# Two heads in 32 rows of the attention output, and a projection over half the blocks

## The edit

The values of heads h and h + 4 stand together with 16 ones between them (values, ones, values). A head of the first half is weighted with the first 32 of these 48 columns, one of the second half with the last 32, so that the blocks of one half have values in the upper 16 rows of each 32 and those of the other half in the lower 16. The table that spreads the denominators is zero where denominators stand, and after the scaling VectorE adds the two blocks; the projection has two blocks instead of four, and its weights have no rows of zeros. The denominators are moved in two transfers. The steps of all lists stay in their order.

```diff
-            p_w = sb("p_w", [P, 4, D])
+            p_w = sb("p_w", [P, CT, D])
...
-            v = [sb(f"v{i}", [P, 2, 3, HEADS, 2 * HS]) for i in range(2)]
+            v = [sb(f"v{i}", [P, 2, 3, HEADS // 2, 3 * HS]) for i in range(2)]
...
                 for part in range(2):
-                    made(pool.affine_select(out=pick_f[:].rearrange("p g (j d) -> p g j d", j=4),
-                                            in_=pick_f[:].rearrange("p g (j d) -> p g j d", j=4),
-                                            compare_op=ALU.not_equal, fill=1.0, base=HEADS * part,
-                                            pattern=[[1, 4], [4, 4], [0, 2 * HS]], channel_multiplier=-1))
+                    for h in range(2):
+                        for c in range(CT):
+                            a = pick_f[:, 2 * c + h].rearrange("p (j s d) -> p j s d", j=4, s=2)[:, :, h]
+                            made(pool.affine_select(out=a, in_=a, compare_op=ALU.not_equal, fill=1.0,
+                                                    base=HEADS * part + HT * h + c, pattern=[[2, 4], [0, HS]],
+                                                    channel_multiplier=-1))
...
-                        act.activation(v[n % 2][first:last, b, kt, :, 0:HS],
-                                       work[b][first:last, col:col + D].rearrange("p (h d) -> p h d", h=HEADS),
+                        act.activation(v[n % 2][first:last, b, kt].rearrange("p h (s d) -> p s h d", s=3)[:, 0:3:2],
+                                       work[b][first:last, col:col + D].rearrange("p (s h d) -> p s h d", s=2, d=HS),
                                        ACT.Copy).then_inc(v_made, 1)
...
-                        act.activation(u[n % 2][:, 2 * ct + j, :], heads_out[j][:, 0:NP], ACT.Copy).then_inc(u_made, 1)
+                        act.activation(u[n % 2][:, CT * j + ct, :], heads_out[j][:, 0:NP], ACT.Copy).then_inc(u_made, 1)
...
-                    act.dma_start(den[:], u[n % 2][HS:P:2 * HS, :, :]).then_inc(den_moved, 16)
+                    rows = HEADS * DEN_CUT // 2
+                    act.dma_start(den[0:rows, :], u[n % 2][HS:P:2 * HS, 0:CT, :]).then_inc(den_moved, 16)
+                    act.dma_start(den[rows:2 * rows, :], u[n % 2][0:P:2 * HS, CT:2 * CT, :]).then_inc(den_moved, 16)
...
-                    dve.wait_ge(den_moved, n * 16 + 16)
+                    dve.wait_ge(den_moved, n * 32 + 32)
...
                         dve.wait_ge(spread_done, n * 4 + g + 1)
-                        dve.tensor_tensor(u[n % 2][:, g, :], u[n % 2][:, g, :], work[g % 2][:, 0:NP], ALU.mult).then_inc(attn_made, 1)
+                        at = u[n % 2][:, CT * (g % 2) + g // 2, :]
+                        dve.tensor_tensor(at, at, work[g % 2][:, 0:NP], ALU.mult).then_inc(attn_made, 1)
+                        if g % 2:
+                            both = u[n % 2][:, g // 2, :]
+                            dve.wait_ge(attn_made, n * 4 + g + 1)
+                            dve.tensor_tensor(both, both, at, ALU.add).then_inc(heads_joined, 1)
...
-                        pe.wait_ge(attn_made, n * 4 + 4)
+                        pe.wait_ge(heads_joined, n * 2 + 2)
...
-                    last = products(o, [(one_rows[:, :], p_bias[:])] + [(u[n % 2][:, g, sl], p_w[:, g, :]) for g in range(4)])
+                    last = products(o, [(one_rows[:, :], p_bias[:])] + [(u[n % 2][:, c, sl], p_w[:, c, :]) for c in range(CT)])
...
-                                             values_at[:, b, kt, HT * ct + 4 * half + j, :],
+                                             values_at[:, b, kt, 4 * ct + j, HS * half:HS * half + 2 * HS],
...
-    wp_t = np.zeros((heads, 2 * hs, D), w_proj.dtype)
-    wp_t[:, :hs, :] = w_proj.T.reshape(heads, hs, D)
+    wp_t = w_proj.T.reshape(2, 2, 4, hs, D).transpose(0, 2, 1, 3, 4)
+    wv_t = w_qkv[2 * D:].T.reshape(D, 2, 2, 4 * hs).transpose(0, 2, 1, 3)
```

More of the change, by code:

```diff
@@ L274, in audio_tower @@
             attn_made = sem("attn_made")
+            heads_joined = sem("heads_joined")
             proj_done = sem("proj_done")
@@ L364, in later_setup @@
                     sp.dma_start(p_w[:], wp_t.rearrange("(c p) n -> p c n", p=P)).then_inc(setup_moved, 16)
-                    sp.wait_ge(pool_setup, 24)
+                    sp.wait_ge(pool_setup, 30)
                     sp.dma_start(table_dram.rearrange("(p n) w -> p (n w)", p=96).bitcast(I32),
@@ L578, in take_v @@
                     if n == 0:
-                        act.wait_ge(pool_setup, 24)
+                        act.wait_ge(pool_setup, 30)
                     act.wait_ge(v_done, n * 2 + b + 1)
@@ L719, in constants @@
                     dve.memset(seen_b[:], 0.0).then_inc(dve_setup, 1)
-                    dve.wait_ge(pool_setup, 24)
+                    dve.wait_ge(pool_setup, 30)
                     dve.tensor_copy(before[:], before_f[:]).then_inc(dve_setup, 1)
@@ L1017, in turn_x @@
                     if n == 0:
-                        pe.wait_ge(pool_setup, 24)
+                        pe.wait_ge(pool_setup, 30)
                     pe.wait_ge(xn_made, n + 1)
@@ L1451 @@
     w_proj = np.asarray(L0_attn_w_proj)
-    heads, hs = 16, D // 16
-    wp_t = np.zeros((heads, 2 * hs, D), w_proj.dtype)
-    wp_t[:, :hs, :] = w_proj.T.reshape(heads, hs, D)
+    hs = D // 16
+    wp_t = w_proj.T.reshape(2, 2, 4, hs, D).transpose(0, 2, 1, 3, 4)
+    wv_t = w_qkv[2 * D:].T.reshape(D, 2, 2, 4 * hs).transpose(0, 2, 1, 3)
     given = {
@@ L1462 @@
         "wqk_t": np.ascontiguousarray(w_qkv[:2 * D].T),
-        "wv_t": np.ascontiguousarray(w_qkv[2 * D:].T),
-        "wp_t": wp_t.reshape(heads * 2 * hs, D),
+        "wv_t": wv_t.reshape(D, D),
+        "wp_t": wp_t.reshape(D, D),
         "b_proj": np.asarray(L0_attn_b_proj).reshape(1, D),
```

## The computation

```python
q, k, v = ...                                   # layernorm(h) @ w_qkv.T, 16 heads of 16
p = jax.nn.softplus(scores); p = p * p          # scores = q @ k.T * hs ** -0.5
p = p * causal
attn = p / (jnp.sum(p, axis=-1, keepdims=True) + 1e-09)
out = jnp.einsum('bhqk,bhkd->bhqd', attn, v)
out = jnp.transpose(out, (0, 2, 1, 3)).reshape(b, t, c)
return jnp.einsum('btc,oc->bto', out, w_proj) + b_proj
```

## Baseline

| | |
|---|---|
| time, median of 3 runs | 1151.63 us (1150.85 to 1154.7) |
| profiled execution | 1148.59 us, span 1146.6 us |
| TensorE (PE) busy | 1012.9 us, 88% |
| VectorE (DVE) busy | 740.3 us, 65% |
| ScalarE (ACT) busy | 598.3 us, 52% |
| GpSimd (POOL) busy | 406.5 us, 35% |

### Its profile

How to read it: one execution, slowest core, us unless ns; L and a number is a source line. 1 busy time by engine, 2 the same in 40 slices (tenths; PEclk the granted TensorE clock), 3 DMA queues, 4 the chain that set the end, 5 groups by cost and what they waited for, 6 DMA issues and landing times. The chain is left out here.

```text
span 1146.6 us, 26167 instructions
## 1 busy us (share of the span) xinstructions
PE 1012.9 (88%) x10624; PEld 900.5 (79%) x10624; DVE 740.3 (65%) x1930; ACT 598.3 (52%) x1062; POOL 406.5 (35%) x540
## 2 busy tenths in 40 slices
PE   2589999999999999999999985209999999999996
PEld 2577888888888888888888864108999999999996
DVE  4488788788987988788898863214453454444541
ACT  2297768667866866776886760104242242241330
POOL 5000004314313323322432343663555445545514
PEclk9799999899998999899999995558999999999999
DMA  7111221311212222121221113130133245234312
GB/s 171 45 44 29 51 63 39 76 38 44 72 45 54 54 56 59 39 74 41 51 64 27 21 24 101 23 91 15 18 116 109 31 109 117 41 111 83 75 18 34
DMA packets 78152, 68.04 MB, mean 59 GB/s; under 512 B 34607, under 2 KB 72920, under 8 KB 77872
## 3 DMA queue, kind: packets, MB, share of 16 engines
q1 hardware_dynamic: 59024, 53.13, 16.5%
q0 software_dynamic: 17408, 12.85, 8.2%
q10 hardware_dynamic: 1600, 0.38, 0.2%
HBM read 36.93 MB, written 20.01 MB: 50 GB/s over the span
## 5 line engine op out<-in xcount | busy, mean ns | idle before, releaser
L1269 POOL DMA_INDIRECT out<-y,lists x64 | 115.7, 1808 | 145.8 <-DVE y L1353 136.7
L1310 ACT ACTIVATE hh<-inner 128x468 fp32r<-128x468 f32 x128 | 71.9, 561 | 172.1 <-PE inner L1401 172.1
L502 POOL DMA_INDIRECT table<-entry,place_i x96 | 137.9, 1436 | 50.1 <-issue 36.5
L1415 PE MATMUL rows<-w2l,hh 128*117 128x256 f32 x512 | 143.7, 281 | 0.0
L592 ACT ACTIVATE probs_all<-score 128x744 f32<-128x744 f32 x128 | 100.7, 788 | 80.9 <-PE score L1120 43.1
L1344 DVE SCALAR_TENSOR_TENSOR hl<-inner,hh 128x468 fp32r<-128x468 f32 x128 | 82.6, 645 | 87.4 <-ACT hh L1310 87.4
L1115 PE MATMUL score<-qm,kh 32*128 32x116 f32 (+2 forms) x1536 | 132.7, 276 | 6.7 <-DVE probs_all L844 4.0
L844 DVE SCALAR_TENSOR_TENSOR probs_all<-score,probs_all 128x744 f32<-128x744 f32 x128 | 118.8, 929 | 25.7 <-ACT probs_all L597 22.0
L1115 PEld LDWEIGHTS score<-qm,kh 32*128 32x128 f32 (+1 forms) x1536 | 102.3, 171 | 28.3 <-DVE probs_all L844 14.2
L473 POOL TENSOR_TENSOR seen<-seen,hot_b 124x8 f32<-124x8 f32 x48 | 9.9, 206 | 316.4 <-DVE hot_b L925 313.9
L986 PE MATMUL work<-mel_wa,xa 120*124 120x256 f32 (+1 forms) x384 | 96.9, 292 | 22.2 <-DMA xb<-xa 22.2
(11 more groups left out here) (180 smaller groups left out, 2693.1 us busy)
## 6 DMA issues: line engine op xcount, KB each, us to landing
probs_all<-in_w_in SPq DMA_DIRECT2D x8, 1024.0 KB, 5.4
xraw<-in_w_out SPq DMA_DIRECT2D x8, 1024.0 KB, 8.9
out<-h SPq DMA_DIRECT2D x16, 372.0 KB
tokens<-xn SPq DMA_DIRECT2D x16, 372.0 KB
xa<-xa SPq DMA_DIRECT2D x16, 310.6 KB
xb<-xa SPq DMA_DIRECT2D x16, 310.6 KB
xraw<-in_x SPq DMA_DIRECT2D x16, 233.8 KB, 4.9
xraw<-in_x SPq DMA_DIRECT2D x16, 232.5 KB, 5.5
```

What stands on the lines that cost most here:

```text
L502: pool.indirect_dma_start(out=table_dram[:, :], out_offset=bass.IndirectOffsetOnAxis(ap=place_i[:T, c, k:k + 1], axis=0), in_=entry[:T, c, ...
L1269: pool.indirect_dma_start(out=out[:, :], out_offset=bass.IndirectOffsetOnAxis(ap=lists_sb[b][:S, s, 0:1].bitcast(U32), axis=0), in_=y[:S, ...
L1310: act.activation(hh[a][:, t, :], inner[t % 4][:, 0:HALF], ACT.Relu).then_inc(inner_hi, 1)
L1415: last = pe.matmul(rows[s % 2][:S, 0:D], h_[:, t, at:at + S], w_[b][:, t, :], start=(k == 0), stop=(k == 3 * ITILES - 1))
```

## Forecast, written ahead of the run

The prediction took TensorE to bound the kernel where the change acts. Removing 41 us of products gave 1110 us at best; 10 us lost in waits and nothing for the start made 1120 us, range 1108 to 1138.

## Timing with the edit

Run time went up by 0.68%.

The changed kernel took 1157.51 us (median of 18 runs, 1151.62 to 1164.19), the kernel before 1150.84 us (18 runs, 1142.07 to 1154.7): a ratio of 1.0068, 95% interval 1.0045 to 1.0091. It is slower by 0.7%. The profiled execution has a span of 1157.2 us, 10.6 us more than before: of the kernel before a run faster than its median was profiled (1148.59 us), of the changed one a slower one (1158.91), so that the traces set the two somewhat further apart than the medians do. The clock granted to TensorE over a whole run was 0.899 to 0.910 in the 18 runs of the changed kernel, and 0.923 to 0.938 in 13 further runs of the kernel before.

What follows compares the result with a forecast made beforehand.

Steps and rivals of the forecast that it cites:

- What bounds the kernel: From 110 to 400 us, TensorE was taken as the bound: busy 282.26 of 290 us, VectorE 245.09, ScalarE 211.25.
- The work removed, 41 us: Projection on TensorE: six products fewer in each of 16 pairs, at 0.43 us each, save 41 us.
- The size of a product, 0.43 us: Projection: one product costs between 0.39 and 0.47 us of TensorE's time, taken as 0.43.
- all of that lies on TensorE's own line: Projection: the whole 41 us saved counts as TensorE time, the upper end of the gain, 1110 us.
- The additions: VectorE, after the scaling: two additions, at most 0.53 us each, 1.1 us a pair, on an engine not the bound.
- a quarter of the gain, 10 us over all pairs, lost in waits: TensorE's next scores wait on VectorE's queries and clamps behind the additions: a quarter of the gain, 10 us, lost.
- the sum: Whole kernel: 41 us less work gives 1110 us, 10 us lost in waits, nothing for the start: 1120 us.
- The start, the second transfer, the layout: Start: six more small GpSimd selections, priced nothing; ScalarE: one more transfer, about 0.56 us; no separate layout term.
- The way to the other side: VectorE's fixed order becomes the bound: over 1.5 us per addition, 3 us a pair, about 1158 us; chance of slower 0.04.

Runs made afterwards that it cites:

- the six kernels: The kernel before, the changed kernel, and four made from the changed one: 1126.36 us, 1168.36 us, 1143.09 us and 1154.35 us.

## Looking back

### Why the prediction was wrong

**The main cause.** The change takes 2.6 us of work a pair from TensorE, and in the steady pairs of the profiled executions the time of a pair rises by 0.71 us, from 40.80 to 41.51. Three things undo the gain: the first tile's part of it turns into a wait, two additions a pair on VectorE hold up data that TensorE needs, and TensorE, thinner in work and with more waits, is granted the full clock (2.4 GHz) for less of the time. With the additions left out (and with them half the heads from the output) the kernel took 1126.36 us instead of 1157.51. With the first tile of each pair back at four blocks, which is more work, it took 1143.09 us, and all of that gain is clock.

Worked out a pair from the six kernels: 1.80 us of the 2.6 are won when nothing else is added (39.77 to 37.97 us at full clock with the additions left out, four blocks against two); the other 0.8 are not won even there. The additions give back 1.00 (37.97 to 38.97), the new layout of the values and the second transfer 0.12 (39.65 to 39.77), and the clock 1.39: time at half clock (1.2 GHz) makes a pair longer by 41.51 - 38.97 = 2.54 us after and by 40.80 - 39.65 = 1.15 before. -1.80 + 1.00 + 0.12 + 1.39 = +0.71. Of the clock's 1.39, 0.96 are there only with the additions (without them half clock costs 39.55 - 37.97 = 1.58 us a pair), so the additions cost 1.96 us a pair in all, 31 us over 16 pairs. Pairs at full clock agree within about 0.2 us where a kernel has several (the changed one has one); the clock's parts are from one execution of each kernel.

**What bounds the kernel.** That TensorE bounds the steady pairs was right for the kernel before: it idled about 1 us in a pair of 39.7 (38.68 us busy), and with two blocks instead of four and no additions a pair fell from 39.77 to 37.97 us at full clock. It was read as if the bound would stay where it was. VectorE had 34.9 us of work in that pair (the prediction had 33, from a pair of 39.3 us) and waits for the other engines in between, so its order was the next bound, less than 2 us away: at 37.97 us TensorE already waited for it, and idled 1.5 us a pair.

**The work removed, 41 us.** The size of a product, 0.43 us, was right: the second and third tiles together shrank by 1.73 us, four products. The step that failed is "all of that lies on TensorE's own line". The first tile's part does not: behind it the logits need a bank that VectorE reads for the low half of the keys, and a wait of 0.53 us came in. From its bias to the scores behind the logits that tile took 3.14 us before and 3.11 after, so 0.03 of 0.87 us were won. Without the additions the wait was still 0.34 us, and the tile took 2.85 us (191.81 to 194.66): 0.29 won.

**The additions.** The prediction had 1.1 us a pair off TensorE's path, and a quarter of the gain, 10 us over all pairs, lost in waits. Each addition took 0.55 us, against 0.53 at most as priced. But VectorE does the queries, a clamp, a maximum and the keys after the second addition without a gap, so the keys come 0.47 us later behind the scaling (3.35 us against 2.88), and the first addition delays the scaling that the second transposition of tokens waits for, 0.2 us. The additions cost 1.00 us a pair at full clock, 16 us over all pairs and not 10, and 0.96 us of clock besides: the term was mis-sized. The kind of loss was the one forecast. Of the 1.00 us, 0.26 are in the first tile (2.85 to 3.11) and about 0.4 in two new waits, on the scaling and on the low half of the turned tokens; the rest was not traced to single waits.

**The clock.** It has no term in the sum, and that is what turned a small gain into a loss. In the pairs the granted clock went from 0.96 to 0.92. In the pair at 400 us it fell after 3.6 us in which TensorE was busy 3.07: half a projection tile, the wait of 0.53 us, and twelve products of 8 columns. With the tile at four blocks TensorE was busy 3.60 of 3.60 us in that place, and of nine falls there none was left. The Trainium skill, page "TensorE: Matmul & The Clock Gate", section "What's actually happening", puts it that "the default state is throttled, and activity releases the throttle". The traces agree: here less work gave a lower clock, 0.95 against 0.97 with no additions on either side and 0.92 against 0.96 for the whole change, and more work gave it back, 0.97.

**The start, the second transfer, the layout.** Taken as nothing or nearly so; with four blocks and no additions the kernel took 1154.35 us, ratio 1.0006 (0.9975 to 1.0038), which bears that out.

**The way to the other side.** The forecast named VectorE's fixed order with over 1.5 us for each addition, 3 us a pair, and 1158 us. The time came out there, 1157.51, but by another sum, and that is luck: the two additions together cost 1.00 us a pair at full clock and 1.96 with their part of the clock, and the rest is the 0.8 us of work a pair that was not won even without them, the layout (0.12) and the clock lost without them too (0.43).

### What to carry to other kernels

Work taken from the busiest engine is worth only the distance to the next chain (here 1.8 of 2.6 us a pair), so lay one steady period of the kernel beside the list of the next engine and see what each saved stretch will wait for. Where TensorE is the bound, look at what is left in the stretch that gets thinner: a wait of half a microsecond beside very narrow products can cost the clock. Here 0.87 us of products put back over such a wait were worth 1.4 us a pair, so dense products can be left where they cover one. Another way would be to put an addition on a nearly full engine behind what others wait for, and not ahead of it; no run here shows what that is worth.

### What the runs showed of the hardware

- More work on TensorE made the kernel faster: 0.87 us a pair of products against zero weights, 1157.51 to 1143.09 us, with the clock at 0.97 instead of 0.92.
- The falls come at the same places of a pair, and a fall in the first tile makes a pair longer by about 1.3 us (40.30 us with one against 38.97 with none).
- A wait alone does not decide it: the pair at 237.36 us has the same wait of 0.53 us and kept the full clock. Why the clock falls in some pairs at a place and not in others, in kernels whose pairs do the same, stays open.
